# The attention layer of a four-layer graph network: two VectorE operands moved from SBUF to PSUM

## What was changed

Bank 3 of PSUM, which the attention pass did not use, gets two tiles: `numbers`, a copy of `iota_row` written once by VectorE at the start of the pass, and `exps`, the edge weights of one group. The comparison that builds the selection matrices reads `numbers` in place of `iota_row`, and the product that makes the messages reads `exps` in place of the ring's last 8 columns. ScalarE now computes the exponential twice for each group, once into the ring as before and once into `exps`, and signals after the second.

```diff
-            T_BANK, N_BANK, S_BANK, A_BANK, X_BANK, O_BANK, Y_BANK = 0, 1, 2, 4, 5, 6, 7
+            T_BANK, N_BANK, S_BANK, E_BANK, A_BANK, X_BANK, O_BANK, Y_BANK = range(8)
...
+            exps = psum[:, E_BANK, 0:K * HEADS].rearrange("p (k h) -> p k h", h=HEADS)
+            numbers = psum[:, E_BANK, P:P + WIN]
...
                     def weights_of_edges(n, u):
                         act.wait_ge(sem("logit"), n + 1)
-                        nc.scalar.activation(ring[:, u, :, D:ROW5], heads(elog), ACT.Exp
-                                             ).then_inc(sem("ex"), 1)
+                        nc.scalar.activation(ring[:, u, :, D:ROW5], heads(elog), ACT.Exp)
+                        nc.scalar.activation(exps, heads(elog), ACT.Exp).then_inc(sem("ex"), 1)
...
                     def select(n, u):
                         dve.wait_ge(sem("slot"), n + 1)
                         nc.vector.tensor_tensor(
-                            sel_of[u], iota_row[:, :].unsqueeze(1).to_broadcast([P, K, WIN]),
+                            sel_of[u], numbers.unsqueeze(1).to_broadcast([P, K, WIN]),
                             dstrel[:, bass.ds(n * K, K)].unsqueeze(2).to_broadcast([P, K, WIN]),
                             ALU.is_equal).then_inc(sem("selected"), 1)
...
                             ring[:, u, :, 0:D].rearrange("p k (h c) -> p k h c", c=CH),
-                            ring[:, u, :, D:ROW5].unsqueeze(3).to_broadcast([P, K, HEADS, CH]),
+                            exps.unsqueeze(3).to_broadcast([P, K, HEADS, CH]),
                             ALU.mult).then_inc(sem("msg"), 1)
...
+                    c(nc.vector.tensor_copy(numbers, iota_row[:, :]))
                     select(0, 0)
```

## What the kernel has to compute

```python
xp = (x @ W).reshape(N, H, C)                      # H = 8 heads, C = 16
a_src = jnp.einsum('nhc,hc->nh', xp, att_src)
a_dst = jnp.einsum('nhc,hc->nh', xp, att_dst)
e = jax.nn.leaky_relu(a_src[src] + a_dst[dst], 0.2)
m = jax.ops.segment_max(e, dst, num_segments=N)
ex = jnp.exp(e - m[dst])
denom = jax.ops.segment_sum(ex, dst, num_segments=N)
alpha = ex / (denom[dst] + 1e-16)
msg = xp[src] * alpha[:, :, None]
out = jax.ops.segment_sum(msg, dst, num_segments=N).reshape(N, H * C)
return out + bias
```

## The kernel as it stood

| what | us |
|---|---|
| median of 3 runs | 12780.5 (12779.22 to 12796.39) |
| the profiled execution, its time | 12792.6 |
| its span in the profile | 12790.8 |
| PE matmul busy, whole span | 7925.9 (62%) |
| VectorE busy | 6252.5 (49%) |
| GpSimd busy | 5914.0 (46%) |
| ScalarE busy | 2594.5 (20%) |
| attention pass, stretch 10800 to 11800: PE / VectorE / ScalarE / GpSimd busy | 556.0 / 484.9 / 298.7 / 576.3 of 1000 |
| granted TensorE clock in that stretch | 0.59 |

### Profiler output for the unedited kernel

How to read it: one execution, slowest core, us unless ns; L and a number is a source line. 1 busy time by engine, 2 the same in 40 slices (tenths; PEclk the granted TensorE clock), 3 DMA queues, 4 the chain that set the end, 5 groups by cost and what they waited for, 6 DMA issues and landing times. The chain is left out here.

```text
span 12790.8 us, 277410 instructions
## 1 busy us (share of the span) xinstructions
PE 7925.9 (62%) x88493; PEld 6890.5 (54%) x88493; DVE 6252.5 (49%) x21529; ACT 2594.5 (20%) x7288; POOL 5914.0 (46%) x5924
## 2 busy tenths in 40 slices
PE   5959999959999963222222527777734555555554
PEld 5848888848888842222222426666623444444442
DVE  8966666636666652111111245555563444444445
ACT  3542222222222230000000011111112232232232
POOL 2324444414444405666666115555513555555551
PEclk8879999989999976655556559999976665655565
DMA  1025444435545452111111134333321111111112
GB/s 33 0 62 121 120 118 120 121 102 121 121 116 120 121 179 79 45 45 45 45 45 45 47 91 106 102 101 105 103 77 44 39 39 38 39 39 39 39 39 54
DMA packets 932244, 980.98 MB, mean 77 GB/s; under 512 B 141878, under 2 KB 826655, under 8 KB 931807
## 3 DMA queue, kind: packets, MB, share of 16 engines
q1 hardware_dynamic: 746488, 587.62, 16.2%
q0 software_dynamic: 185216, 386.21, 12.9%
q10 hardware_dynamic: 487, 6.55, 0.2%
HBM read 851.78 MB, written 134.46 MB: 77 GB/s over the span
## 5 line engine op out<-in xcount | busy, mean ns | idle before, releaser
L469 POOL DMA_INDIRECT ring<-att_table,idx x1592 | 1639.1, 1030 | 1224.4 <-ACT idx L460 769.0
L469 POOL DMA_INDIRECT ring<-rel_table,idx x1568 | 1490.1, 950 | 778.7 <-issue 464.1
L1160 PE MATMUL psum<-state,ring 128*128 128x128 bf16 x24420 | 1630.3, 221 | 174.0 <-issue 133.5
L534 PE MATMUL psum<-sel,ring 128*128 128x128 f32 x3136 | 652.6, 397 | 1635.3 <-DVE sel L503 1053.0
L1160 PEld LDWEIGHTS psum<-state,ring 128*128 128x128 bf16 x24420 | 1405.0, 99 | 371.9 <-issue 272.8
L1114 DVE TENSOR_SCALAR state<-iota_row,state 128x128 f32<-128x128 f32 x5684 | 1541.0, 357 | 5.4 <-PE psum L1174 5.4
L534 PEld LDWEIGHTS psum<-sel,ring 128*128 128x128 f32 x3136 | 617.8, 304 | 1670.7 <-DVE sel L503 1081.8
L1306 POOL DMA_INDIRECT state<-hyp_table,state x980 | 944.0, 963 | 796.9 <-ACT state L1383 556.7
L1093 POOL DMA_INDIRECT ring<-gcn_table,idx x812 | 783.4, 965 | 901.0 <-ACT idx L1138 752.6
L1093 POOL DMA_INDIRECT ring<-rows,idx x812 | 789.3, 972 | 887.1 <-ACT idx L1138 747.8
L1107 DVE TENSOR_SCALAR ring<-state,iota_col 128x640 bf16<-128x640 bf16 x1628 | 565.7, 390 | 1212.7 <-DMA state<-drow 835.3
(11 more groups left out here) (397 smaller groups left out, 13515.0 us busy)
## 6 DMA issues: line engine op xcount, KB each, us to landing
state<-xparts SPq DMA_DIRECT2D x1207, 192.0 KB
state<-drow SPq DMA_DIRECT2D x814, 160.0 KB
rel_table<-tout SPq DMA_DIRECT2D x98, 512.0 KB, 2.6
state<-srow SPq DMA_DIRECT2D x393, 96.0 KB
ring<-rows SPq DMA_DIRECT2D x70, 448.0 KB
ring<-att_table,idx POOLq DMA_INDIRECT x1592
ring<-rel_table,idx POOLq DMA_INDIRECT x1568
rows<-acc SPq DMA_DIRECT2D x42, 448.0 KB
```

The costliest lines, as they stand in the source:

```text
L469: pool.indirect_dma_start(out=ring[:, u, k, 0:width], out_offset=None, in_=table, in_offset=bass.IndirectOffsetOnAxis(ap=idx[:, u, k:k + 1 ...
L534: last = nc.tensor.matmul(psum[:, u % 2, 0:WIN], ring[:, u, k, 0:D], sel[:, u % 2, k, :], start=(k == 0), stop=(k == K - 1))
L1160: last = nc.tensor.matmul(rowsP[v][:, j * P:(j + 1) * P], reach[v][:, t, j * P:(j + 1) * P], xwin[v][:, t, i, :], start=(t + i == 0), stop ...
```

## On the chip

The kernel now needs 0.55% more time.

The changed kernel takes 12847.6 us (12834.8 to 12860.2, 8 runs) against 12779.0 us of the kernel before (12756.1 to 12796.4, 8 runs): a ratio of 1.0055, 95% interval 1.0044 to 1.0066. It is slower by 69 us, where 90 us less were forecast, and the time lies above the stated range. The attention pass, from its first selection to its last message product, grew from 2850 to 2917 us in the two profiled executions, 67 us; the loss is all there.

What follows compares the result with a forecast made beforehand. No engine saturated in the attention pass; part of the gathers' time and the weights-to-messages-to-sums chain on the path. 115 us saved less about 25 us for the exponential: 90 us less, 12690 us, range 12600 to 12790.

Steps and rivals of the forecast that it cites:

- What the change was to remove: Attention pass: gathers delayed by VectorE operations with two SBUF inputs, some 0.086 us each, 0.69 us a group, 135 us over 196 groups.
- 85% of the saved 135 us: Attention pass: of the 135 us of gather delay removed, about 85%, 115 us, was taken as lying on the path.
- the second exponential: Attention pass, ahead of the message product: adds at most 0.256 us a group, 50 us in all; about 25 us counted.
- The message product's hold-up: Attention pass: a gather started 0.32 us after the two-SBUF-operand message product took 1.72 us; an undisturbed one took 0.94.
- The way to the other side: Attention pass: earlier gathers only lengthen GpSimd's 718.5 us index wait, exponentials lie on the slot-freeing chain: 12820 us; slower given 0.12.

## Afterwards

### Why the prediction was wrong

**What the change was to remove, it removed.** The prediction said that VectorE operations with two SBUF operands delay gathers, by 0.086 us each in the mean, and that one operand in PSUM would end it. The mean gather went from 1.030 to 0.945 us in the attention layer, and the message product and the selection kept their 1.22 and 1.23 us. The Trainium skill (SBUF — State Buffer, section on the two separate sides) says that a VectorE operation with two SBUF inputs and a GpSimd operation that reads SBUF exclude each other; by that rule one operand in PSUM sets the gathers free, and the traces agree, with the 0.945 us.

**The step that failed: that 85% of the saved 135 us would lie on the path.** None of it did. GpSimd saved 0.68 us a group and waited 1.02 us more for its next indices, 4.83 in place of 3.81 us. The prediction had seen that VectorE stood still until a gather ended, and took it that a good part of the gathers' time was therefore on the path. It had not asked what held VectorE there. It was TensorE's signals, which arrived late while gather packets flowed: 24 products that ended at 11019.9 us by the profile were signalled at 11026.8 us. Over the groups of the changed kernel the signal was 5.9 us late in the median. With seven of eight gathers replaced by memsets on the same engine, VectorE went on 0.19 us after the same products and the waits of this kind vanished.

**The main cause of the slower time** is, as far as the runs show, that the hold-up of a group's first gather by the selection had been useful, and that the change took it away. Before, that gather was held for some 0.45 us in about half of the groups, and its first packet came 2.1 us after the gather's start and not 1.6. Three findings speak for it; the times in them are ratios to the kernel before on the same chip:

- With the selection alone reading PSUM the kernel took 1.0046 (1.0029 to 1.0063), though nothing was added to any group and the gathers got shorter. On the same chip all of the change but the selection took 1.0019.
- With the first gather of each group made late by hand, by 0.26 us after its indices, the kernel with the selection alone from PSUM took 0.9989, in place of 1.0046, and a group 14.13 us in place of 14.91. The changed kernel went to 1.0024, from 1.0055 (measured again as 1.0058). In both pairs the two kernels ran on different chips.
- In the changed kernel TensorE's signal of the turned selection comes 5.66 us into the group, against 3.36 in the kernels that have the second exponential but build the selection from SBUF. ScalarE waited 180.9 us for it in 2700 us, in 73 groups, and 76.1 us before it could write the next indices, against 2.2 and 2.7 us in the one of these whose message product reads PSUM. With the first gather made late the signal came at 3.06 us and the waits were 1.3 and 24.3 us.

By the ratios, about 0.3% of the 0.55% (40 us) goes to the freed first gather. This size is an estimate across chips. The changed kernel was not run on the slower chips (12905 us for the kernel before, against 12780) on which its parts and, with it, the late first gather were measured, and in microseconds the groups are alike: 14.62 and 14.59 us in the changed kernel, 14.64 with the first gather late, 14.57 with the second exponential alone, 14.58 with the message product from PSUM added to it. So one other account is not excluded for the changed kernel: that groups which run one by one take 14.6 us on either chip, while only the kernel before, where some run in pairs (14.32 us on the faster chip), is slower on the slower ones. Then the second exponential, with which every group already ran alone, would carry most of the loss. Neither it alone on a faster chip nor the changed kernel on a slower one was measured. The cost of the selection alone stands apart from this, as it has one exponential and was compared on one chip.

**The second exponential was sized rightly by the ratio.** The prediction put it at 25 us. Alone, with both VectorE operations on SBUF, it cost a ratio of 1.0016 (1.0007 to 1.0026), some 20 us, on a slower chip. The parts are not a plain sum: with the second exponential the traces show the groups one by one, where before some ran in pairs, and the selection alone, 1.0046, lost more than the 0.3% that the late first gather gave back in the changed kernel.

**The message product's hold-up, from which the prediction took its mechanism, was only a part of the excess.** The longest delay of a gather, 1.72 us, was its work, but of the 0.69 us a group that the prediction put down to it, 0.29 us came with the message product and 0.37 us with the selection. Once the second exponential is in, little of it is left: taking it away as well shortened the gathers by 0.12 us a group, and the kernel took 1.0019 against 1.0016. What freeing the gathers from the message product is worth in the kernel before, with one exponential, was not measured.

**The way to the other side had been named, and its time was short.** It said that GpSimd's earlier finish would only lengthen its wait while each exponential lay on the chain, 12820 us. GpSimd's wait did grow, and the exponential did cost; the 12847.6 us go past that time, by the ratios through the first gather that came too early, which it did not have.

**The TensorE clock does not go with the times.** Its granted share in 9800 to 12500 us fell from 0.60 to 0.56. But on one chip the selection alone from PSUM was slower (1.0046) at 0.59 than the second exponential alone (1.0016) at 0.58, and the changed kernel with its first gather late had 0.52 and lost less than half as much by its ratio.

What stays open is how packets delay the signals, and why some get through: with the message product and the second exponential the turned selection is signalled 3.36 us into the group, 1.3 us after the first packet, and the maxima, whose products follow on those of the windows (the running sums, signalled at 5.0 us), only at 11.8. Which late signal makes the selection alone cost 1.0046 is open too: ScalarE's wait for the turned selection was 63.6 us there and grew to 208.5 us with the late first gather that took the loss away.

### What to carry to other kernels

A wait that ends as another engine's run ends does not put that run's length on the path: find the signal that came late, and whether the work behind it was long done. Where an engine idles for a quarter of its time, 3.8 of 14.3 us a group here, time saved on it may be worth nothing, as here; follow that idle wait to its source first. A contention between two engines can also set the order of their work; before removing one, try the order without it, by a pause in place of the hold-up, and keep the delay if it is what helps. Measure what a pause really moves: 0.92 us of memset and wait moved the next gather by 0.26 us. And compare two kernels on one chip: where they ran on different ones, a ratio to a third kernel is sure only if that ratio was seen to carry over.

### What the runs showed of the hardware

TensorE's signals came late while indirect gathers ran, in one group by 6.9 us; over 2700 us VectorE and ScalarE waited 1131 and 205 us for such signals in the changed kernel, and none with an eighth of the gathers. From the end of ScalarE's index write to the first gather's start it took 0.81 us, and 1.07 us with a small memset and its wait between them. Another 1.2 us of pause before the third gather of each of 196 groups, 237 us of GpSimd's time, left the kernel at 1.0033 times the kernel before. VectorE's operations can be long beside GpSimd's memsets: with them in place of gathers VectorE's cast of 72 columns took 949 ns in the mean, as this group of 9800 to 11500 us shows, against 198 ns for the same step in the kernel before and 215 in the changed one. That the memsets held it up is argued and not shown.

```profile
L2131 DVE CAST tout<-tout 128x72 bf16<-128x72 f32 x179 | 169.9, 949 | 1.4
```
